# Score passes in the middle of a step's value passes, in an attention kernel of 16 heads

### What is the reference?

```python
xn = layernorm(x)                        # x: 1 x 2048 x 128
q, k, v = split(xn @ w_qkv.T)            # 16 heads of 64
q = q * cos + rotate_half(q) * sin + fenc
k = k * cos + rotate_half(k) * sin + fenc
attn = softmax(q @ k.T * 64 ** -0.5)     # 2048 x 2048 for each head
s = (attn @ v) @ w_out.T + b_out
g = silu(ffn(xn))                        # 64 experts, 8 per token, and 2 shared
out = x + s * g
```

### Which lines change?

In each step of TensorE's loop the two score passes of three steps ahead, which stood first, are put between the fourth and the fifth value pass. The auxiliary items are still handed out in their order, one behind each score pass and the rest behind later value passes.

```diff
                     parts = [(times_v, L, i) for i in range(2 * QT)]
                     if not (last and L + LEAD >= PAIR_STEPS):
-                        parts = [(scores, L + LEAD, 1), (scores, L + LEAD, 0)] + parts
+                        parts[QT:QT] = [(scores, L + LEAD, 1), (scores, L + LEAD, 0)]
                     for what, step, i in parts:
                         what(step, i, g)
```

### What does the profiler show before the change?

One profiled execution on the slowest core, in us unless ns is written; L12 is line 12 of the kernel. 1 busy time (PEld: TensorE's weight loads), 2 busy tenths in 40 slices (PEclk: granted clock), 3 DMA queues, 4 the chain that ended last, 5 costly groups with the idle time before them and its releaser, 6 DMA issues.

```text
span 1359.8 us, 41844 instructions
## 1 busy us (share of the span) xinstructions
PE 1314.7 (97%) x17363; PEld 862.5 (63%) x17363; DVE 1194.9 (88%) x2143; ACT 1202.0 (88%) x1916; POOL 1153.4 (85%) x1190
## 2 busy tenths in 40 slices
PE   6988999999999999999999999999999999999997
PEld 3766656666666666666666666666656666666665
DVE  6687789998989898988999898989898999989885
ACT  5866689999999989989999999998999899989987
POOL 5866779897989889888989798988988898979867
PEclk9999999999999999999999999999999999999999
DMA  6001102020212112120202020212112020203101
GB/s 198 37 12 32 40 17 69 14 71 6 51 31 52 32 35 52 25 59 17 69 17 67 9 63 18 53 30 48 39 32 52 18 69 18 67 10 74 33 2 32
DMA packets 38876, 56.82 MB, mean 42 GB/s; under 512 B 9184, under 2 KB 20864, under 8 KB 38016
## 3 DMA queue, kind: packets, MB, share of 16 engines
q1 hardware_dynamic: 38688, 54.16, 15.9%
HBM read 11.01 MB, written 1.05 MB: 9 GB/s over the span
## 4 chain that ended last, share of the span: by engine, by line
PE 66%; ACT 12%; DVE 10%; POOL 6%; issue 5%; DMA 1%; SPq 0%; POOLq 0%; ACTq 0%; DVEq 0%
PE ps_s L660 12%; PE ps_s L661 12%; PE ps_a L475 11%; PE ps_o L688 6%; PE ps_o L687 6%; PE ps_o L685 6%; ACT ph L865 5%; POOL pl L1319 3%; DVE max_p L1022 3%; ACT ps_s L876 3%; ACT pf L873 2%; PE ps_a L498 2%; DVE pl L1161 1%; DVE turn L1033 1%; PE ps_h L452 1%
## 5 line engine op out<-in xcount | busy, mean ns | idle before, releaser
L1319 POOL TENSOR_TENSOR pl<-pf,ph 128x512 f16<-128x512 f32 x640 | 731.0, 1161 | 106.7 <-ACT pf L873 102.9
L1022 DVE TENSOR_REDUCE max_p<-ps_a 128x1 f32<-128x512 f32 x1007 | 677.4, 682 | 84.9 <-PE ps_a L475 72.0
L865 ACT ACTIVATE ph<-ps_s 128x1024 f16<-128x1024 f32 x512 | 529.8, 1035 | 74.6 <-PE ps_s L661 67.9
L685 PE MATMUL ps_o<-v,ph 128*128 128x65 f16 x4096 | 447.0, 192 | 3.1 <-POOL pl L1319 2.2
L687 PE MATMUL ps_o<-v,ph 128*128 128x64 f16 x4096 | 447.5, 193 | 0.0
L688 PE MATMUL ps_o<-v,pl 128*128 128x65 f16 x4096 | 446.1, 192 | 0.0
L685 PEld LDWEIGHTS ps_o<-v,ph 128*128 128x128 f16 x4096 | 380.6, 96 | 69.1 <-POOL pl L1319 3.1
L687 PEld LDWEIGHTS ps_o<-v,ph 128*128 128x128 f16 x4096 | 376.6, 96 | 69.0 <-issue 0.3
L660 PE MATMUL ps_s<-qm,km 128*128 128x512 f16 x1024 | 387.9, 379 | 10.8 <-DVE pl L1161 9.9
L661 PE MATMUL ps_s<-qm,km 66*128 66x512 f16 x1024 | 389.9, 381 | 0.0
L475 PE MATMUL ps_a<-km,qm 128*128 128x512 f16 x1007 | 382.1, 379 | 0.0
(11 more groups left out here) (197 smaller groups left out, 1407.5 us busy)
## 6 DMA issues: line engine op xcount, KB each, us to landing
swapped<-turn SPq DMA_DIRECT2D x256, 64.0 KB, 2.1
km<-qk_hi SPq DMA_DIRECT2D x32, 128.0 KB, 2.3
qm<-qk_hi SPq DMA_DIRECT2D x32, 128.0 KB, 2.4
qm<-qk_lo SPq DMA_DIRECT2D x32, 128.0 KB, 2.4
km<-qk_hi SPq DMA_DIRECT2D x64, 64.0 KB, 2.0
qm<-qk_hi SPq DMA_DIRECT2D x16, 256.0 KB, 3.5
km<-qk_lo SPq DMA_DIRECT2D x16, 256.0 KB, 4.1
w_sb<-w SPq DMA_DIRECT2D x2, 1024.0 KB, 6.8
```

The costliest lines, as they stand in the source:

```text
L685: mm(dst[:, 0:OW], ph[:, L % 4, c], v_sb[a][:, kt, 0:OW], start=(kt == 0 and qt == 0), stop=False, skip_group_check=True)
L865: nc.scalar.activation(ph[:, L % 4, :].rearrange("p (i q) -> p i q", i=2), ps_s[:, L % 2, :, :], ACT.Exp, scale=SCALE)\
L1022: V.tensor_reduce(max_p[:, U % 2, qt, kc:kc + 1], src, AX.X, ALU.max).then_inc(aux_free, 1)
L1319: G.tensor_tensor(pl[:, L % 4, c], pf[:, n % PF, :], ph[:, L % 4, c], ALU.subtract).then_inc(pl_pool, 1)
```

### What were the times without the change?

| | before |
|---|---|
| median of 3 runs | 1362.08 us (1359.82 to 1362.47) |
| the profiled execution | 1361.55 us, span 1359.8 us |
| TensorE (PE) busy | 1314.7 us, 97% |
| ScalarE (ACT) busy | 1202.0 us, 88% |
| VectorE (DVE) busy | 1194.9 us, 88% |
| GpSimd (POOL) busy | 1153.4 us, 85% |
| chain that ended last, share on PE | 66% |
| granted TensorE clock, mean | 0.993 |

### What happened to the run time?

| | before | after |
|---|---|---|
| median | 1361.57 us (1359.82 to 1362.47, 4 runs) | 1401.72 us (1399.8 to 1403.2, 4 runs) |
| span of the profiled execution | 1359.8 us | 1400.5 us |

A forecast was written before the change was run, and what follows sets the result against it. TensorE was taken to set the pace in the pair loop. Stalls at 63 unit ends, about 0.7 us each, give 45 us; with 40% taken off, 26 us are left, so 1387 us, range 1367 to 1408.

The forecast's parts named there:

- The direction and the cause: At unit ends, the next unit's first value pass waits for ScalarE's accumulator copy: 45 us over 63 ends; slower, chance 0.85.
- The size of one wait: At a unit end: 1.1 us with bare value passes, 0.6 us with a projection or v item, mean about 0.7 us.
- What the others give back: ScalarE, VectorE and GpSimd catch up during stalls, removing part of TensorE's own waits: 40% of 45 us, leaving 26 us.
- figure of 30.3 us: In the pair loop before the change, TensorE's idle time, mostly score passes waiting for VectorE's low part: 30.3 us in all.
- The middle position by itself: Between score passes TensorE has the same work and the score bank frees as before, so waits on VectorE stay.
- The other side: Value passes fill score passes' waits on VectorE, unit-end stalls hidden: half of 30.3 us goes, 1347 us; chance of faster 0.08.

### Why was the prediction right?

**The direction and the cause.** It said that the change puts the first value pass of a unit directly behind the last ones of the unit before, and so behind ScalarE's copy of the accumulator. That is the main cause of the measured 40.15 us: matmuls waited for the copy once before, 0.2 us, and wait at all 63 unit ends now, 40.7 us in the trace. With the wait taken out, the changed order took 1368.04 us and not 1401.72, so the wait is worth 33.7 us; with it taken out of the old order the time stayed (1361.89 us). With the scores moved in the first step of each unit alone, one step in eight, the kernel already took 1400.97 us. With the copy made 0.48 us later, the changed order took another 24.5 us and the old one nothing more (1359.4 us).

**The size of one wait.** It took 1.1 us for a unit end with nothing but value passes, 0.6 us where a longer item stands among them, about 0.7 us in the mean, 45 us in all. From the starts of the matmuls in the trace after, the 18 unit ends of the first kind, every fourth and three more at the end of the loop, lost 0.97 to 1.57 us, 1.11 in the mean. Of the other 45, 37 show 0.48 us idle and lost 0.65, and eight lost 0.78 to 1.03. All 63 lost 51 us: the 40.7 us of the rows and about 0.16 us at each that a matmul's drawn length hides. The mechanism was right, and the term was 6 us low.

**What the others give back.** It took 40% of the stall as given back, because the other engines catch up meanwhile, and named no row for that share. Of about 51 us, 33.7 reached the time, so a third was given back. The share came near by luck, as most of it lay in waits that the prediction didn't have. In the changed order without the wait for the copy, matmuls waited 4.7 us for VectorE's low part, 6.3 us for GpSimd's low parts and 2.9 us for an auxiliary bank; in the changed kernel itself they waited 1.0 us, 2.1 us and not at all. That is 10.8 us less in the rows, of which 3.7 us are the score passes' waits for VectorE; with 0.16 us hidden at each of 32 stalls fewer it comes, by an estimate, to 16 of the 17 us given back. Its figure of 30.3 us for that wait before the change was read from the weight loads; the matmuls themselves waited 7.7 us.

**The middle position by itself.** It took this as free, since from one score pass to the next TensorE has the same work. This was the step that failed: it cost 6.15 us, with the copy's wait out of both orders 1368.04 us against 1361.89. The work between two score passes is the same, but other distances shrank. A step's first four value passes lost the 1.3 us of scores and maxima that stood ahead of them and covered the wait for GpSimd's low parts (5.3 us more). The item that turns the row maxima takes over the bank of a projection made in the step before. By the order in the kernel it now has nine value passes behind that projection and not ten, and ten, not fourteen, behind the maxima that VectorE reduces ahead of it (2.9 us). Less wait for VectorE's low part made up for 4.6 us of this; 2.5 of the 6.15 us stand in none of these waits, and their cause stays open.

**The other side.** Its way to a faster kernel was that value passes fill the waits of score passes on VectorE, which it put at half of 30.3 us. Without the copy's wait the matmuls of score passes did wait less, 4.7 us and not 9.3, but more was lost to the two waits above.

**The number.** The 1387 us forecast came out 15 us low, within the range of 1367 to 1408. By an estimate from the figures above, some 6 us of this are the middle position's own cost, 4 us the stall's size and 3 us the share given back; all went the same way, and the range was wide enough.

### What carries over to other kernels?

Before moving work inside a software-pipelined loop, go through the distances between every pair of instructions that a wait joins, at the loop's seams above all: here seven steps in eight cost 6 us together, and the eighth, which lost the 1.3 us of work that covered the copy of a single accumulator, cost five times as much. A wait that the profile shows as 0.6 us in total may be hidden by work that the change takes away; the length of the cover and of the copy say what will come out. And a weight load's wait is not the matmul's: the 30.3 us of one were 7.7 us of the other. If the order must change, keep independent work between the last use of a single buffer and its next first use; with the scores put back ahead of the value passes in a unit's first step the kernel took 1367.85 us in place of 1401.72.

### What did the runs show of the hardware that had not been expected?

A matmul row of 65 columns is drawn 0.19 us long, while such matmuls start every 0.03 us; an idle time ahead of one is therefore about 0.16 us shorter in the trace than what the engine lost. Over the 63 stalls behind ScalarE's copy that is 10 us that the list of waits doesn't hold.

The accumulator is laid out over 512 columns, of which ScalarE reads 260. The Trainium skill, "PSUM — Partial Sum Buffer", section "PSUM bank collisions raise a hardware error", says that TensorE may not write a bank that ScalarE reads in the same partitions at that time, even at other addresses; by that, a second accumulator would need a bank of its own. No run here shows it.
